# Attention loop of an eight-core spectral kernel: the zeroth column's filter, matmul and small sums put at other places, the last sums copied sooner, partial sums added by TensorE

### What is the reference?

```python
x = x + _L0_conv_ref(_gn(x), ...)
x = x + _L1_conv_ref(_gn(x), ...)
# in _L1_conv_ref (T = 32 images, 32 heads)
scores = einsum('bntk,bnsk->bnts', qf, kf) / sqrt(Hs * Ws)
p_attn = softmax(scores)
av = einsum('bnts,bnsk->bntk', p_attn, vf)
p = _fno_layer(av, Pcw, Psw, H, W)                 # heads back to one channel
a = _inorm(p + xa, attn_w, attn_b)
an = _inorm(a, norm2_w, norm2_b)
m = _fno_layer(an, m0cw, m0sw, H, W, inner_norm=True, act=True)
m = _fno_layer(m, m1cw, m1sw, H, W, inner_norm=True)
out = _inorm(m, mon_w, mon_b) + a
```

### Which lines change?

- `filter_only([0])` on DVE moves from behind step 1's first head copy and table to right behind `copy_flat(1)`.
- The two `herm` matmuls move on PE from the start of step 2 to step 3, behind its last heads, and write bank 6 in place of bank 7; `by_mode(2)` no longer waits for `zero_done`.
- `column_zero` is split: `zero_bases` (2 instructions) runs in step 4 ahead of `filtered(4)`, `zero_energies` (3) in step 5 behind the first head copy, `zero_crosses` (5) in step 6 behind the first head copy.
- `copy_flat(LAST)` runs ahead of `crosses(16, 28)`.
- The last two reductions (modes 28 to 32) are no longer added to the totals by DVE. PE sums the totals over the partitions ahead of the first `keep_clock`, and adds the sum of the last parts in the same bank behind it. The sum of the energies is now in bank 3, not in bank 5.

```diff
-            conv_tot, cross_tot = ps[5][:, 0:T], ps[2][:, 0:T]
+            conv_tot, cross_tot = ps[3][:, 0:T], ps[2][:, 0:T]
+            herm_bank = ps[6][:, 2 * P:2 * P + 2 * T]
...
-                    if m == 2:
-                        pe.wait_ge(conv_ready, 2)
-                        nc.tensor.matmul(ps[7][:, 0:T], K("herm"), conv[:, 0:T], start=True, stop=True)
-                        nc.tensor.matmul(ps[7][:, T:2 * T], K("herm"), spec_o[:, 0:T], start=True, stop=True).then_inc(herm_ps, 1)
                     heads(pe, fs[0])
                     if m < 4:
                         pixels(m)
                         heads(pe, fs[1])
-                        if m == 2:
-                            pe.wait_ge(zero_done, 2)
                         by_mode(m)
                         heads(pe, fs[2])
+                        if m == 3:
+                            pe.wait_ge(conv_ready, 1)
+                            nc.tensor.matmul(herm_bank[:, 0:T], K("herm"), conv[:, 0:T], start=True, stop=True)
+                            nc.tensor.matmul(herm_bank[:, T:2 * T], K("herm"), spec_o[:, 0:T], start=True, stop=True).then_inc(herm_ps, 1)
                         turned(m)
...
                 turned(LAST)
+                pe.wait_ge(cross_done, 1)
+                nc.tensor.matmul(cross_tot, K("twos"), x_rows[:, :], start=True, stop=False)
+                pe.wait_ge(conv_done, 1)
+                nc.tensor.matmul(conv_tot, K("twos"), e_rows[:, :], start=True, stop=False)
                 keep_clock(ps[6], CLOCK4)
 
-                pe.wait_ge(cross_done, 1)
-                nc.tensor.matmul(cross_tot, K("twos"), x_rows[:, :], start=True, stop=True).then_inc(chain_in, 1)
-                pe.wait_ge(conv_done, 1)
-                nc.tensor.matmul(conv_tot, K("twos"), e_rows[:, :], start=True, stop=True).then_inc(chain_in, 1)
+                pe.wait_ge(cross_done, 2)
+                nc.tensor.matmul(cross_tot, K("twos"), x_part[:, :], start=False, stop=True).then_inc(chain_in, 1)
+                pe.wait_ge(conv_done, 2)
+                nc.tensor.matmul(conv_tot, K("twos"), e_part[:, :], start=False, stop=True).then_inc(chain_in, 1)
                 keep_clock(ps[6], CLOCK4)
...
-                    link(nc.vector.tensor_reduce(part[:, :], products[:, lo * T:hi * T].rearrange("p (f t) -> p t f", t=T), AX.X, ALU.add))
-                    ins = tt(total[:, :], total[:, :], part[:, :], ALU.add)
+                    ins = nc.vector.tensor_reduce(part[:, :], products[:, lo * T:hi * T].rearrange("p (f t) -> p t f", t=T), AX.X, ALU.add)
                     if hi == MF:
                         ins.then_inc(last_done, 1)
+                        return
+                    link(ins)
+                    ins = tt(total[:, :], total[:, :], part[:, :], ALU.add)
+                    if lo == 16:
+                        ins.then_inc(last_done, 1)
+                        dve.wait_ge(last_done, 1)
                     else:
                         link(ins)
...
-                    if m == 2:
-                        column_zero()
+                    if m == 1:
+                        filter_only([0])
...
-                    if m == 1:
-                        filter_only([0])
+                    if m == 5:
+                        zero_energies()
+                    if m == 6:
+                        zero_crosses()
...
                     late_table(2 * m + 1)
+                    if m == 4:
+                        zero_bases()
...
-                crosses(16, 28)
                 copy_flat(LAST)
+                crosses(16, 28)
                 energies(16, 28)
```

More of the change, by code:

```diff
@@ L1764, in cross_only, with zero_energies, zero_crosses @@
                     link(tt(ysp[:, c], ysp[:, c], spec_o[:, c], ALU.mult))
-                def column_zero():
+                def zero_energies():
                     dve.wait_ge(herm_ps, 1)
-                    link(nc.vector.tensor_copy(herm_sq[:, :], ps[7][:, 0:T]))
-                    nc.vector.tensor_copy(xg[0][:, :], ps[7][:, T:2 * T]).then_inc(zero_done, 1)
-                    dve.wait_ge(zero_done, 2)
+                    link(nc.vector.tensor_copy(herm_sq[:, :], herm_bank[:, 0:T]))
                     link(stt(herm_sq[:, :], herm_sq[:, :], K("half_energy"), herm_sq[:, :], ALU.mult, ALU.mult))
                     link(tt(e_rows[:, :], e_rows[:, :], herm_sq[:, :], ALU.add))
+                def zero_crosses():
+                    link(nc.vector.tensor_copy(xg[0][:, :], herm_bank[:, T:2 * T]))
                     link(stt(xg[0][:, :], xg[0][:, :], K("half_energy"), xg[0][:, :], ALU.mult, ALU.mult))
@@ L1778, in column_zero, with zero_bases @@
                     link(tt(x_rows[:, :], x_rows[:, :], xg[1][:, :], ALU.add))
+                def zero_bases():
                     link(nc.vector.tensor_copy(base_rows[0:1, T:2 * T], ysp[0:1, 0:T]))
@@ L1836, in _ @@
                         energies(1, 16)
+                copy_flat(LAST)
                 crosses(16, 28)
-                copy_flat(LAST)
                 energies(16, 28)
```

### What does the profiler show before the change?

How to read it: one execution, slowest core, us unless ns; L and a number is a source line. 1 busy time by engine, 2 the same in 40 slices (tenths; PEclk the granted TensorE clock), 3 DMA queues, 4 the chain that set the end, 5 groups by cost and what they waited for, 6 DMA issues and landing times.

```text
span 431.5 us, 11171 instructions; the slowest of 8 cores (425.8 to 431.5 us)
## 1 busy us (share of the span) xinstructions
PE 326.0 (76%) x4714; PEld 203.3 (47%) x4714; DVE 322.5 (75%) x681; ACT 159.4 (37%) x488; POOL 59.9 (14%) x53
## 2 busy tenths in 40 slices
PE   0489466546556778867669998999798878998876
PEld 0475233323324345543435485446466554776553
DVE  2659568744579987866788887986867678998885
ACT  3663111111211222221211735664444322566763
POOL 1000000000000000999206400000000000400005
PEclk9999888976999998999998999999969979999899
DMA  7999999999999999999992074201111131000014
GB/s 195 327 330 324 325 343 333 339 327 340 320 341 338 339 327 332 337 337 330 311 323 99 2 192 127 76 2 52 52 52 52 52 107 41 2 2 0 1 43 155
DMA packets 22466, 85.51 MB, mean 198 GB/s; under 512 B 1872, under 2 KB 10192, under 8 KB 14096
## 3 DMA queue, kind: packets, MB, share of 16 engines
q1 hardware_dynamic: 21904, 82.35, 58.1%
q10 hardware_dynamic: 512, 2.45, 2.0%
HBM read 78.50 MB, written 6.29 MB: 196 GB/s over the span
## 4 chain that ended last, share of the span: by engine, by line
PE 51%; DVE 23%; issue 13%; ACT 7%; DMA 5%; SPq 0%; DVEq 0%; ACTq 0%
PE banks L522 15%; PE banks L499 9%; DVE bulk L902 4%; PE banks L925 3%; DMA xs<-in_x 3%; DMA bulk<-in_w 3%; ACT bulk L609 3%; PE banks L1360 2%; PE banks L1293 2%; PE banks L407 2%; PE banks L489 2%; DVE bulk L2000 2%; PE banks L423 2%; PE banks L321 2%; PE banks L430 2%
## 5 line engine op out<-in xcount | busy, mean ns | idle before, releaser
L522 PE MATMUL banks<-bulk 128*32 128x256 f32 x1040 | 75.8, 409 | 63.1 <-issue 31.5
L609 ACT COPY bulk<-banks 64x128 f32<-64x128 f32 x130 | 35.3, 271 | 145.4 <-PE banks L499 144.6
L670 DVE TENSOR_TENSOR twin<-banks,cst 128x512 f32<-128x512 f32 x64 | 44.2, 690 | 51.2 <-PE banks L522 50.1
L522 PEld LDWEIGHTS banks<-bulk 128*32 128x32 f32 x1040 | 32.8, 114 | 92.0 <-ACT bulk L609 42.9
L306 POOL TENSOR_TENSOR bulk<-coef,cst 128x1024 f32<-128x1024 f32 x24 | 47.1, 2013 | 193.4 <-DVE coef L797 170.8
L673 DVE TENSOR_REDUCE mixed<-twin 128x64 f32<-128x512 f32 x64 | 66.6, 1041 | 2.2
L499 PE MATMUL banks<-cst,bulk 128*64 128x128 f32 x520 | 45.8, 300 | 1.0 <-DVE bulk L359 1.0
L499 PEld LDWEIGHTS banks<-cst,bulk 128*64 128x64 f32 x520 | 29.4, 145 | 29.4 <-issue 25.0
L932 ACT COPY bulk<-banks 128x512 f32<-128x512 f32 x45 | 25.1, 591 | 29.6 <-PE banks L925 29.5
L925 PE MATMUL banks<-bulk 32*32 32x256 f32 x1056 | 29.7, 410 | 4.0 <-issue 1.7
L1293 PE MATMUL banks<-cst,bulk 128*64 128x128 f32 x256 | 21.6, 318 | 3.9 <-DVE bulk L1993 2.9
(11 more groups left out here) (347 smaller groups left out, 552.3 us busy)
## 6 DMA issues: line engine op xcount, KB each, us to landing
bulk<-in_w SPq DMA_DIRECT2D x64, 1024.0 KB, 14.7
xs<-in_x SPq DMA_DIRECT2D x4, 512.0 KB, 9.1
g_d<-mixed SPq DMA_DIRECT2D x16, 128.0 KB, 2.6
mixed<-g_d SPq DMA_DIRECT2D x4, 512.0 KB, 3.9
mix_d<-twin SPq DMA_DIRECT2D x8, 256.0 KB, 2.2
mixed<-mix_d SPq DMA_DIRECT2D x4, 512.0 KB, 4.6
out<-bulk SPq DMA_DIRECT2D x8, 256.0 KB, 2.3
bulk<-in_vp ACTq DMA_DIRECT2D x1, 1120.0 KB, 13.7
```

The lines of the kernel that those rows point to most:

```text
L522: last = nc.tensor.matmul(bank[32 * q:32 * q + 32, b * KY * T:(b + 1) * KY * T], operands[:, at:at + 4 * KY], weights_of(j)[:, k * KY * T: ...
L609: last = nc.scalar.copy(x_tiles[rows, j % XTILES, :, f, :], spec_bank(j)[rows, 0:2 * PAIRS].rearrange("p (m a) -> p m a", a=2))
L670: tt(t.rearrange("p (s k o) -> p s k o", s=SETS, k=KY), ps[4 + j % 4].rearrange("p (s k o) -> p s k o", s=SETS, k=KY), K("own_ky").unsquee ...
```

### How long did it take before?

| what | us |
|---|---|
| median of 3 runs (lowest, highest) | 434.39 (433.74, 434.65) |
| profiled execution, its own time | 433.33 |
| span of its slowest core, core 0 | 431.5 |
| spans of cores 1 to 7 | 428.9, 431.2, 427.1, 428.8, 428.6, 425.9, 425.8 |
| core 0: PE, DVE, ACT, POOL busy | 326.0, 322.5, 159.4, 59.9 |
| core 0: mean granted clock of TensorE, share of full | 0.937 |

### What was predicted before the run?

Bound: PE and DVE waiting in steps 1 and 2, `column_zero` and half clock, and late `copy_flat(7)`. Terms 1.0 + 4.6 + 1.0 - 0.4 - 0.1 + 1.06 + 0.1 + 2.1 = 9.4 us: 434.39 to 425.0, range 422.8 to 429.5.

### Did it help?

The edit saved 1.6% of the run time.

The changed kernel takes 426.81 us in the median of four runs (425.46 to 428.06), the kernel before 434.14 beside it (433.74 to 434.65). The ratio is 0.9836, interval 0.9811 to 0.9861: 7.3 us less. The forecast was 425.0 in 422.8 to 429.5, so the range held and the point was 1.8 us too low; rival B, at 427.1, lies nearer. (On the chips of the experiments some executions were disturbed; the ratios leave those out, so that a ratio can differ from the quotient of two medians.)

What follows compares the result with a forecast made beforehand.

Steps and rivals of the forecast that it cites:

- rival B: Loop's end: the half clock stays on the core that ends last; 427.1 us, chance 0.12.
- Step 1: Loop step 1: the filter fits in DVE's idle 1.05 us and `by_mode(1)` starts sooner; 1.0 us gained.
- Step 2: Loop step 2: the ten instructions, both PE gaps and the half clock go; 11.01 to 6.4, 4.6 us gained.
- Step 3: Loop step 3: DVE's waits of 0.47 and 0.46 for a late PE go; 1.0 us gained.
- rival C: Steps 2 and 3 stay at 7.5 us each, as PE and DVE hand heads back and forth; 427.1, chance 0.10.
- Step 4: Loop step 4: `zero_bases` has no cover, as PE waits for `copy_flat(5)` behind it; 0.4 us lost.
- steps 5 and 6: Loop steps 5 and 6: the three and five moved instructions fit in DVE's idle time; 0.1 us lost.
- `copy_flat(7)`: End of the loop: the last flat copy comes sooner, PE waiting for nothing else there; 1.06 us gained.
- Partial sums: Behind the loop: DVE drops two additions, PE has two more matmuls ahead of `keep_clock`; 0.1 us gained.
- Clock at the end: 2.1: Loop's end, core 0: PE's idle 2.27 us shrinks to 1.2 and the clock holds; 2.1 us gained.
- The loads: Ahead of the first residual: the last load lands in time, 1.1 of 4.4 us to spare left, so hidden.
- Rival A: The half clock stays in the loop, wherever it falls; 3.1 us less gain, 428.1 us, chance 0.18.

Runs made afterwards that it cites:

- the undo: The change with the last flat copy put back behind the crosses: 424.51 us, ratio 0.9864 to the kernel before.
- the repetition: The change itself measured once more, nothing altered, on another chip: 422.53 us, ratio 0.9825 to the kernel before.

### Why the prediction held, and where it missed

- *What bounds the kernel* held: the two waits of PE and `column_zero` were the bound of steps 1 and 2, as the timelines had it.
- *Step 1*: 8.90 on core 6, 8.70 to 8.93 on all, for 8.7. ACT is the next limit, as said.
- *Step 2*: 6.71 for 6.4. *Step 3*: 6.72 for 6.5. The two gave 5.1 of 5.6. Within the term, the split was off: the half clock's own share was put at 3.1 and is 1.9 to 2.3. PE being idle while it waits for DVE may hide part of its slowness; no run takes that apart. PE is nearly or wholly busy in both steps now (6.34 and 6.72), which is what rival C said; it took back 0.5, not 2.1.
- *Step 4* cost 0.40, *steps 5 and 6* 0.06 and about 0.07, as the idle time in the earlier trace rows led one to expect. *`copy_flat(7)`* gave 1.06 by the undo.
- *Partial sums* were put at 0.1: 0.22 at full clock, and -0.5 at half clock.
- *Clock at the end: 2.1* is the step that failed, and rival B is what came. PE's gap did shrink to 1.2, and core 0 did keep its clock, but cores 3, 6 and 7 fell, which had kept theirs in the kernel before. The argument had been that core 1 kept its clock behind such a gap, one core as evidence for eight. Behind the change's gaps of 0.57 to 1.21 us three of eight fell, and four in the repetition. The kernel before already spoke against a rule by the gap: six of its cores kept their clock, behind gaps of 1.19 to 1.76, and of cores 2 and 6, with the same 1.76, core 2 fell. The fall cost core 6 1.7 us in that stretch. Without it, the span would have been that of core 2, 422.2, and 422.1 was forecast. So this step makes up the miss in the profiled execution (425.63 for 423.9), but only because the earlier start of step 1, 0.59, makes up for the 0.6 us short in steps 1 to 3, which is luck. Core 0 itself ended at 421.9, with 422.1 forecast, by the same luck: it began step 1 0.79 earlier.
- *The loads* were to be hidden with 1.1 to spare. Core 0 waited 0.22, seven cores did not.
- *The range:* its lower end was called the better bounds of steps 1, 2 and 3 together, 2.2. Those make 0.25 + 0.6 + 0.5 = 1.35; the 2.2 takes in the better bounds of step 4, steps 5 and 6 and the partial sums as well.
- *Rival A* fell, in the loop at least: no half clock in any step of any core after the change. The fall follows two gaps of 1.06 to 1.23 us (8 of 8 cores before, 8 of 8 with the column put back). It came on 1 of 7 with the first filled, on none with both filled, and on none with step 1's gap of 0.79 to 1.26 and only 0.53 in step 2 (the filter put back). The Trainium skill ("TensorE: Matmul & The Clock Gate", "HAM oscillation — how this bites in real kernels") ties such falls to waits for data much longer than these; here the two gaps were 1.06 to 1.23 us and filling them was enough, so the measurement decides.

### What carries over to other kernels?

Small work that nobody waits for belongs in an idle gap of its engine, and the length that a step then has is read from the neighbour with the same work and no wait. Short standstills of TensorE that follow each other can be dear beyond their own length: fill them with useless matmuls no longer than the gap, or take their cause away. Count on it that a clock fall which strikes some cores can strike the slowest, and read all cores of the kernel before as well before saying that an edit cures it; what a cure gives is only what the next core leaves.

### What did the runs show of the hardware?

- At the loop's end the length of PE's standstill did not decide the fall of the clock. Behind 1.20 or 1.21 us, 3 of 5 cores of the change fell and 3 of 6 of its repetition; behind 0.57 to 1.02 us, none of 3 and 1 of 2. With the filter put back, 8 of 8 fell behind 0.75 to 1.21 us. Behind 2.27 us, 8 of 8 fell with the flat copy put back; in the kernel before, 2 of 8 fell behind 1.19 to 2.27 us. With 1.12 us of matmuls put into the change's gap 1 of 8 fell, with 1.98 us none. Why equal cores differ is open.
- The rest, from the first residual on, can be shorter behind a longer fall. On the eleven cores with 8.35 to 8.37 us from the flat copy to the norms it took 66.0 to 66.4 us; with 7.44 to 7.47 it took 67.2 to 68.2. But one core with 8.55 took 67.8, and cores 0 and 2 of the kernel before, with 8.10 and 8.23, took 67.7 and 67.6. Cores that hadn't fallen there had 65.9 to 67.9, so that rest varies by itself, and what decides it was not tried.
- `keep_clock`'s two matmuls of 128x512 took 1.96 us at full clock and 3.56 on the core that had fallen.
